# Distance stage: how often two taps share a tile, and where

## The chip, the cores and the metric

The kernel runs on all 8 cores of one Trainium2 chip, two images on each core, with no exchange between cores. The metric is the device time of the slowest core in microseconds, as a median over runs.

## The reference, cut to what matters

Two layers of a metaformer on 16 images of 128 channels and 28 x 28 pixels. The change lies in the first operation of the first layer, a distance in place of a convolution:

```python
x = x + _L0_conv_ref(_ln_c(x), L0_conv_W)

def chunk_fn(wc):
    return jnp.sum(jnp.abs(wc[None, :, :, None] - P[:, None, :, :]), axis=2)
neg_l1 = -jax.lax.map(chunk_fn, Wch)
```

`P` holds the nine 3 x 3 taps of each of the 128 channels, `Wch` the 128 filters. For each image, filter and pixel, 128 x 9 absolute differences are added up. The value of the result is the negative of that sum (the other terms of the reference cancel in it). A spectral filter follows, then an ordinary convolution and a mixture of experts; the change doesn't touch them.

## The kernel before, in words

`layer0_distance` writes |w - p| as 2 max(w, p) - w - p. The sums of w and of p are formed apart and added once. What is left is, for every filter and tap, a tile of 128 channels x 2 images x 784 pixels with max(z, w), where z is the normalised image shifted by the tap and w one number per channel, and then its sum over the channels.

The 128 filters are four groups of 32 (`GROUPS`, `PER_GROUP`). One **step** is one tile of each group, four tiles. `tiles_of_group` (L94) lists a group's tiles: filter by filter, for each the nine taps in the order `TAP_ORDER`. The tiles of a step are shared between two engines:

- ScalarE makes a tile with one activation (L431): Relu(z - w), which is max(z, w) less w; a sign table written by GpSimd in `layer0_distance` (L398, runs from `act_runs`) sets the constant right.
- VectorE makes a tile with one maximum (L565).
- A **merged** tile holds two taps. VectorE makes the maximum for the first tap over the full frame (L568) and then, with a second instruction (L577), adds the maximum for the second tap to it. `MERGES` (L73) says at which filters this is done, and for which two taps: at positions 1 and 3 of every four filters, where a group's position is shifted by its number, `(g + j) % TURN`. A merged tile saves a group one tile, so four filters are 34 steps rather than 36, and all 32 filters are 272 steps.

`plan_steps` (L117) decides who makes which tile. It goes through the steps with two running sums, one for ScalarE and one for VectorE, adds what each is bound to do (a merged tile 0.93 + 1.70, a piece of other work 1.1) and gives each single tile to whoever would be done earlier. The plan is made for eight filters, and the eight after them have it again.

TensorE (L647 to L656) adds the four tiles of a step over the channels: for each of four quarters of the pixels one matmul per group with a selector as weights (L655), 16 in a step, each in the profile with two records, so 32. The four groups write to four strips of 32 rows. The accumulators stay in PSUM for the whole stage.

The tiles lie in `diff`, which has `SLOT_SETS` = 4 sets of four tiles. What sets the order is therefore this wait on VectorE, and the same one on ScalarE (L427, L428):

```python
if n >= SLOT_SETS:
    dve.wait_ge(set_free, n - SLOT_SETS + 1)
```

and on TensorE a wait for all tiles of its step (L647, L648). Each engine takes its steps in order.

In the first half other work lies between the steps. VectorE mixes the candidates of the spectral filter's matrices in four pieces, seven instructions each (`matrix_step`, L529 to L550), one piece per 34 steps (`matrix_place`, L111); ScalarE cuts three parts of each piece to a lower precision (L421). VectorE also adds up neighbours of the image (L502, steps 26 to 29) and signs of the filters (L524 to L527, steps 42 to 45); ScalarE copies for it (L423, L426). TensorE transforms a filter (L642, steps 20 to 44) and adds the images and constants (L628 to L632, steps 60 to 84).

Of the kernel before, what the change touches and what calls it, by code (L numbers as in the profile page):

```python
# [19 lines left out]
TAPS = 9  # L20
# [8 lines left out]
GROUPS = 4  # L29
PER_GROUP = C // GROUPS  # L30
# [39 lines left out]


TAP_ORDER = (4, 3, 5, 7, 1, 6, 8, 0, 2)
MERGES = {1: (3, 0), 3: (5, 2)}  # L73
TURN = GROUPS
STEPS_PER_TURN = TURN * TAPS - len(MERGES)
STEPS = PER_GROUP // TURN * STEPS_PER_TURN
ACT_TILE, DVE_TILE, DVE_MERGE = 1.45, 0.93, 1.70
DVE_MATRIX, DVE_EXTRA = 1.1, 0.03

# [14 lines left out]
def tiles_of_group(g):  # L94

    out = []
    for j in range(PER_GROUP):
        base, merged = MERGES.get((g + j) % TURN, (None, None))
        out += [Tile(j, tap, merged if tap == base else None) for tap in TAP_ORDER if tap != merged]
    return out  # L100


MATRIX_AT = {8: 0, 10: 1, 12: 2, 14: 3, 16: 4, 22: 5, 28: 6}
CUT_AT = {19: 0, 25: 1, 31: 2}
PLAN_J = 2 * TURN
PLAN_STEPS = PLAN_J // TURN * STEPS_PER_TURN
FILTER_STEP, FILTER_EVERY = 20, 8
SUMS_STEP, EDGES_AT, SIGNS_STEP, EDGES_STEP = 26, 36, 42, 52


def matrix_place(n):  # L111

    piece, at = divmod(n, STEPS_PER_TURN)
    return (piece, at) if piece < PIECES else (None, None)


def plan_steps():  # L117

    steps = list(zip(*(tiles_of_group(g) for g in range(GROUPS))))
    for first in range(0, STEPS, 2 * PLAN_STEPS):  # L120
        act, dve = 0.0, 0.0
        for n in range(first, first + PLAN_STEPS):
            tiles = steps[n]
            dve += DVE_EXTRA
            if matrix_place(n)[1] in MATRIX_AT:
                dve += DVE_MATRIX
            for t in tiles:
                if t.merged is not None:
                    dve += DVE_TILE + DVE_MERGE
            for t in tiles:  # L130
                if t.merged is None:
                    t.on_act = act + ACT_TILE <= dve + DVE_TILE
                    if t.on_act:
                        act += ACT_TILE
                    else:
                        dve += DVE_TILE
            for t, same in zip(steps[n + PLAN_STEPS], tiles):
                t.on_act = same.on_act
    return steps


DISTANCE_STEPS = plan_steps()


def act_runs():

    on = {(t.j, t.tap, g) for tiles in DISTANCE_STEPS for g, t in enumerate(tiles) if t.on_act and t.j // PLAN_J % 2 == 0}
    runs = []
    for j, tap, g in sorted(on):
        if (j, tap, g - 1) not in on:  # L150
            stop = g
            while (j, tap, stop) in on:
                stop += 1
            runs.append((slice(j, j + PLAN_J + 1, PLAN_J), tap, slice(g, stop)))
    return runs


# [131 lines left out]
def layer0_distance(nc, dram, const, gates, x, fp, parts_stored, mat, mat_in):  # L289
# [6 lines left out]
    with ExitStack() as ctx:  # L296
# [90 lines left out]
        @block.gpsimd  # L387
        def _(pool):
            pool.memset(z[:, :, 0:1], 0.0).then_inc(framed, 1)
            pool.memset(z[:, :, T + 1:T + 2], 0.0).then_inc(framed, 1)  # L390
            pool.memset(selectors[:], 0.0).then_inc(tables_ok, 1)
            pool.wait_ge(tables_ok, 1)
            pool.memset(selectors[:, 0:PER_GROUP * PER_GROUP:PER_GROUP + 1], -2.0).then_inc(tables_ok, 1)
            pool.memset(ones[:], 1.0).then_inc(ones_ok, 1)
            pool.memset(signed[:], 1.0).then_inc(tables_ok, 1)
            pool.wait_ge(tables_ok, 3)
            for filters, tap, gs in act_runs():
                v = pool.memset(signed[:, filters, tap, gs], -1.0)  # L398
            v.then_inc(tables_ok, 1)

        @block.scalar
        def _(act):
# [10 lines left out]
            for n, tiles in enumerate(DISTANCE_STEPS):  # L413
                piece, at = matrix_place(n)
                if at in CUT_AT:

                    part = CUT_AT[at]
                    act.wait_ge(combined, MATRIX_STEPS * piece + 5 + part)
                    if piece and part == 0:
                        act.wait_ge(parts_stored, 16 * piece)  # L420
                    act.activation(mpart[:, part], ab[:], ACT.Copy).then_inc(cut, 1)  # L421
                if n == SUMS_STEP - 1:
                    act.activation(row3[:], z[:, :, 1:1 + T], ACT.Copy).then_inc(sum_copied, 1)  # L423
                if n == SUMS_STEP + 2:
                    act.wait_ge(summed, 2)
                    act.activation(box[:], row3[:], ACT.Copy).then_inc(sum_copied, 1)  # L426
                if n >= SLOT_SETS:  # L427
                    act.wait_ge(set_free, n - SLOT_SETS + 1)  # L428
                for g, t in enumerate(tiles):
                    if t.on_act:  # L430
                        act.activation(placed(n, g, t), image(t), ACT.Relu, bias=neg[:, t.j, t.tap, g:g + 1]).then_inc(act_tile, 1)  # L431
            act.wait_ge(constants_taken, 1)
            act.wait_ge(set_free, STEPS)
            for q in range(0, QUARTERS, 2):
# [3 lines left out]
        def _(dve):  # L438
# [90 lines left out]
            def matrix_step(piece, i):  # L529

                done = MATRIX_STEPS * piece + i
                if i == 0:
                    dve.wait_ge(cand_in, 16 * (piece + 1))
                if done:
                    dve.wait_ge(combined, done)
                if i == 0:
                    v = dve.tensor_scalar(total[:], cand[:, 0], wts[:, 0:1], None, ALU.mult)
                elif i < N_OPT:
                    v = dve.scalar_tensor_tensor(total[:].rearrange("p a c -> p (a c)"), cand[:, i].rearrange("p a c -> p (a c)"),
                                                 wts[:, i:i + 1], total[:].rearrange("p a c -> p (a c)"), ALU.mult, ALU.add)  # L540
                elif i == N_OPT:
                    if piece:
                        dve.wait_ge(cut, 3 * piece)
                    dve.tensor_tensor(ab[:, 0], total[:, 0], total[:, 1], ALU.add)
                    v = dve.tensor_tensor(ab[:, 1], total[:, 0], total[:, 1], ALU.subtract)
                else:
                    part = i - N_OPT - 1
                    dve.wait_ge(cut, 3 * piece + part + 1)
                    v = dve.tensor_tensor(ab[:], ab[:], mpart[:, part], ALU.subtract)
                v.then_inc(combined, 1)  # L550
# [3 lines left out]
            for n, tiles in enumerate(DISTANCE_STEPS):  # L554
# [33 lines left out]
                if n == EDGES_STEP + 2:  # L588
# [3 lines left out]
                    dve.tensor_copy(edge_sum[:].rearrange("p (g j) -> p j g", g=GROUPS),  # L592
                                    fp[2][0:RG, 0:C].rearrange("p (j g) -> p j g", g=GROUPS)).then_inc(constants_taken, 1)
                piece, at = matrix_place(n)
                if at in MATRIX_AT:
                    matrix_step(piece, MATRIX_AT[at])
            dve.wait_ge(set_free, STEPS)
            for q in range(1, QUARTERS, 2):
# [3 lines left out]
        def _(pe):  # L602
# [9 lines left out]
            for n, tiles in enumerate(DISTANCE_STEPS):  # L612
# [36 lines left out]
                for q in range(QUARTERS):  # L649
                    b, h = divmod(q, 2)  # L650
                    for g, t in enumerate(tiles):
# [3 lines left out]
                        mm = pe.matmul(to, selectors[:, t.j * PER_GROUP:(t.j + 1) * PER_GROUP], at,  # L655
                                       start=(n == 0), stop=(n == STEPS - 1), skip_group_check=True)  # L656
                mm.then_inc(set_free, 1)
# [952 lines left out]
```

## Time and profile before

| | |
|---|---|
| median of 3 runs | 1133.84 us (1133.36 to 1134.2) |
| profiled execution | 1132.97 us |
| its span, slowest core | 1131.1 us (the eight cores: 1127.5 to 1131.1) |
| granted TensorE clock, mean of the span | 0.978 to 0.983 |
| distance stage, first to last tile matmul | 21.3 to 746.2 us |

The spans leave out what lies around the first and the last instruction, here 1.9 us. A page of the profile gives the busy time of each engine, the costliest groups of instructions, and what ended the idle time ahead of them. Busy is the time in which at least one instruction of the engine is under way; instructions of ScalarE and VectorE overlap by about a tenth of a microsecond, so the mean duration of one times its count is more than the busy time, and what one costs is read from start to start. Step boundaries are counted off: step n begins with the record 32 n of L655.

### The profile page before, as it was taken

The numbers are of one execution on the slowest core, as the hardware profiler recorded it, in microseconds if no ns is written. First come the engines' busy times: TensorE is split into PE (matmuls) and PEld (weight loads), VectorE is DVE, ScalarE is ACT, GpSimd is POOL, SyncE is SP. The second block draws the span as 40 slices with busy tenths as digits, with TensorE's granted clock in tenths as the row PEclk, the third lists the DMA queues.
The fourth block names the chain that finished last, engine by engine and source line by source line (L and its number), as shares of the span: only waits on it lengthen the run. The fifth ranks groups of instructions, "written<-read, shape, count | busy, mean of one in ns | idle before, by whom it ended". The sixth has DMA issues, their size and how long they took to land. (4 is left out here: it accounts for less than half of the span.)

```text
span 1131.1 us, 28619 instructions; the slowest of 8 cores (1127.5 to 1131.1 us)
## 1 busy us (share of the span) xinstructions
PE 1076.3 (95%) x12865; PEld 584.4 (52%) x12865; DVE 908.9 (80%) x1127; ACT 873.5 (77%) x834; POOL 24.4 (2%) x220
## 2 busy tenths in 40 slices
PE   6998989999998999999999999988999999989896
PEld 4544647554543436545545545555555555545542
DVE  6999999999999999999999999956766666603311
ACT  5999999999999999999999999945656555500210
POOL 2000000000000000000000000010000000200010
PEclk8998999999999999999999999998999999989998
DMA  6001300400310095000000000033011101269996
GB/s 174 2 23 45 82 2 1 104 2 2 62 43 1 21 197 113 2 1 2 2 2 2 2 2 1 2 94 131 5 32 33 53 11 49 53 168 342 349 299 208
DMA packets 28324, 76.82 MB, mean 68 GB/s; under 512 B 4192, under 2 KB 14402, under 8 KB 26202
## 3 DMA queue, kind: packets, MB, share of 16 engines
q1 hardware_dynamic: 27066, 73.07, 22.7%
q8 instruction: 102, 1.67, 0.6%
q0 software_dynamic: 704, 1.21, 0.4%
q10 hardware_dynamic: 432, 0.70, 0.2%
q14 instruction: 20, 0.16, 0.0%
HBM read 65.52 MB, written 9.44 MB: 66 GB/s over the span
## 5 line engine op out<-in xcount | busy, mean ns | idle before, releaser
L655 PE MATMUL a_acc<-a_diff,a_selectors 128*32 128x378 f32 (+3 forms) x8704 | 697.2, 481 | 20.1 <-ACT a_diff L431 13.6
L431 ACT ACTIVATE a_diff<-a_z,a_neg 128x1512 f32<-128x1512 f32 (+2 forms) x486 | 701.4, 1563 | 9.5 <-PE a_acc L655 5.1
L655 PEld LDWEIGHTS a_acc<-a_diff,a_selectors 128*32 128x32 f32 x8704 | 366.6, 111 | 348.4 <-issue 208.7
L565 DVE TENSOR_SCALAR a_diff<-a_z,a_w 128x1458 f32<-128x1458 f32 (+2 forms) x538 | 498.8, 993 | 8.2 <-PE a_acc L655 6.9
L987 PEld LDWEIGHTS bm_gp<-h_hats,k_mat 128*128 128x128 bf16 x2048 | 94.3, 98 | 78.7 <-ACT h_gf L1080 37.5
L987 PE MATMUL bm_gp<-h_hats,k_mat 128*128 128x96 bf16 (+1 forms) x2048 | 113.2, 208 | 3.8 <-PEq L673 3.7
L577 DVE SCALAR_TENSOR_TENSOR a_diff<-a_z,a_w,a_diff 128x1512 f32<-128x1512 f32 x64 | 114.6, 1791 | 1.1
L1080 ACT ACTIVATE bm_gf<-bm_gp 128x384 f32<-128x384 f32 (+1 forms) x128 | 58.2, 496 | 45.2 <-PE bm_gp L987 44.9
L1048 DVE COPY bm_gf<-bm_gp 128x384 f32<-128x384 f32 (+1 forms) x128 | 67.2, 562 | 32.0 <-PE bm_gp L987 31.4
L1048 DVE COPY h_gf<-bm_gp 128x384 f32<-128x384 f32 (+1 forms) x128 | 66.5, 561 | 32.8 <-PE bm_gp L987 32.6
L1080 ACT ACTIVATE h_gf<-bm_gp 128x384 f32<-128x384 f32 (+1 forms) x128 | 56.7, 495 | 37.1 <-PE bm_gp L987 37.0
L568 DVE TENSOR_SCALAR a_diff<-a_z,a_w 128x1568 f32<-128x1568 f32 x64 | 66.2, 1034 | 2.0 <-PE a_acc L655 1.9
L1016 PE MATMUL bm_yp<-bm_gf,bm_uc 128*32 128x512 f32 (+2 forms) x544 | 56.5, 494 | 0.0
L1016 PE MATMUL bm_yp<-h_gf,bm_uc 128*32 128x512 f32 (+2 forms) x544 | 55.3, 494 | 0.0
L1145 PE MATMUL cc_inv<-k_mat 96*128 96x392 f32 (+1 forms) x64 | 24.8, 554 | 4.5 <-DMA k_mat<-in_idft 4.5
L267 ACT ACTIVATE k_px<-cc_xpad 128x392 f32<-128x392 f32 x4 | 2.1, 530 | 31.4 <-DVE cc_xpad L277 31.2
L267 ACT ACTIVATE k_px<-cr_z 128x392 f32<-128x392 f32 x4 | 2.1, 530 | 30.0 <-DVE cr_z L277 29.6
L1183 DVE TENSOR_TENSOR k_mat<-cc_inv,k_mask 128x392 f32<-128x392 f32 x4 | 2.2, 562 | 28.5 <-PE cc_inv L1145 28.4
L1169 PE MATMUL cc_inv<-cc_xpad,cc_w 128*128 128x392 f32 x72 | 23.9, 493 | 1.2 <-DVE cc_xpad L282 1.2
L1145 PEld LDWEIGHTS cc_inv<-k_mat 96*128 96x128 f32 (+1 forms) x64 | 13.7, 216 | 16.0 <-issue 9.7
L1471 DVE COPY k_px<-ce_op 128x512 f32<-128x512 f32 x4 | 2.8, 692 | 22.8 <-PE ce_op L1440 22.8
L1193 DVE SCALAR_TENSOR_TENSOR k_x<-cc_inv,cc_bias,k_x 128x392 f32<-128x392 f32 x4 | 2.5, 626 | 21.3 <-PE cc_inv L1169 21.3
(226 smaller groups left out, 437.3 us busy)
## 6 DMA issues: line engine op xcount, KB each, us to landing
k_w1a<-in_w SPq DMA_DIRECT2D x10, 2048.0 KB, 21.9
k_mat<-in_mat SPq DMA_DIRECT2D x4, 2048.0 KB, 15.6
k_mat<-scratch_mat_parts SPq DMA_DIRECT2D x16, 512.0 KB, 20.0
k_mat<-in_w SPq DMA_DIRECT2D x4, 2048.0 KB, 44.9
scratch_mat_parts<-k_mat SPq DMA_DIRECT2D x4, 768.0 KB, 7.0
scratch_utab<-h_gf SPq DMA_DIRECT2D x5, 576.0 KB, 6.4
bm_uc<-scratch_utab SPq DMA_DIRECT2D x5, 576.0 KB, 4.2
k_mat<-in_idft SPq DMA_DIRECT2D x2, 1274.0 KB
```

Source lines behind the costliest of these rows:

```text
L267: act.activation(grid(self.sq[:, q]), self.inner(q), ACT.Square).then_inc(self.squared, 1)
L431: act.activation(placed(n, g, t), image(t), ACT.Relu, bias=neg[:, t.j, t.tap, g:g + 1]).then_inc(act_tile, 1)
L565: dve.tensor_scalar(placed(n, g, t), image(t), scalar, None, ALU.max).then_inc(dve_tile, 1)
L568: dve.tensor_scalar(tile(n, g), z[:, :, t.dx:t.dx + T], scalar, None, ALU.max).then_inc(dve_tile, 1)
L577: dve.scalar_tensor_tensor(under, z[:, :, dx:dx + T - W], w[:, t.j, t.merged, g:g + 1], under, ALU.max, ALU.add)\
L655: mm = pe.matmul(to, selectors[:, t.j * PER_GROUP:(t.j + 1) * PER_GROUP], at, start=(n == 0), stop=(n == STEPS - 1), skip_group_check=True)
L987: mm = pe.matmul(gp[:, q % GB, e * 2 * nf:(e + 1) * 2 * nf], mat[:, odd, q * EQ + e], sp_["hats"][:, odd].rearrange("p (r f) -> p r f", r= ...
L1016: mm = pe.matmul(yp[RG * g:RG * (g + 1), y, columns], table[:, quad, ri, YR // 2 * odd:YR // 2 * odd + YR], matrices[:, columns.start // w ...
L1048: copy(out, gp[:, q % GB, 0:EQ * 2 * nf].rearrange("p (e f) -> p e f", e=EQ)).then_inc(g_taken, 1)
L1080: take(act, lambda o, i: act.activation(o, i, ACT.Copy), 0, g_act, y_act)
L1145: return pe.matmul(inv[2 * k + p][:, 0:HALF], ys[0:used, n, B * p + k], idft[0:used, n, p], start=(n == 0), stop=(n == last))
L1169: mm = pe.matmul(acc[q][:, 0:HALF], w[:, tap], xpad[:, b, r0:r0 + ROWS, dx:dx + W], start=(tap == 0), stop=(tap == TAPS - 1))
```

## The change

It is in the tables and the plan alone; the instructions are the same ones. `MERGES` is now two tables over eight filters, one for the first 16 filters of a group and one for the last 16, and the shift between groups is two filters (`(j + 2 * g) % TURN`). In the first half three of eight filters have a merged tile (69 steps for eight filters), in the second four of eight (68 steps). That makes 56 merged tiles in place of 64 and 274 steps in place of 272. `plan_steps` takes turns of eight filters as they come now, and shares the tiles between ScalarE and VectorE by the same rule and costs. The pieces of matrix work stay 34 steps apart (`MATRIX_EVERY`). The other lines of the kernel have moved down by one.

```diff
--- before.py
+++ after.py
@@ -70,10 +70,11 @@
 
 
 TAP_ORDER = (4, 3, 5, 7, 1, 6, 8, 0, 2)
-MERGES = {1: (3, 0), 3: (5, 2)}
-TURN = GROUPS
-STEPS_PER_TURN = TURN * TAPS - len(MERGES)
-STEPS = PER_GROUP // TURN * STEPS_PER_TURN
+TURN = 2 * GROUPS
+MERGES = {0: (3, 0), 3: (5, 2), 6: (3, 0)}, {1: (3, 0), 3: (5, 2), 5: (3, 0), 7: (5, 2)}
+TURNS = PER_GROUP // TURN
+TURN_STEPS = [TURN * TAPS - len(MERGES[2 * i // TURNS]) for i in range(TURNS)]
+STEPS = sum(TURN_STEPS)
 ACT_TILE, DVE_TILE, DVE_MERGE = 1.45, 0.93, 1.70
 DVE_MATRIX, DVE_EXTRA = 1.1, 0.03
 
@@ -95,31 +96,31 @@
 
     out = []
     for j in range(PER_GROUP):
-        base, merged = MERGES.get((g + j) % TURN, (None, None))
+        base, merged = MERGES[2 * j // PER_GROUP].get((j + 2 * g) % TURN, (None, None))
         out += [Tile(j, tap, merged if tap == base else None) for tap in TAP_ORDER if tap != merged]
     return out
 
 
 MATRIX_AT = {8: 0, 10: 1, 12: 2, 14: 3, 16: 4, 22: 5, 28: 6}
 CUT_AT = {19: 0, 25: 1, 31: 2}
-PLAN_J = 2 * TURN
-PLAN_STEPS = PLAN_J // TURN * STEPS_PER_TURN
+MATRIX_EVERY = 34
 FILTER_STEP, FILTER_EVERY = 20, 8
 SUMS_STEP, EDGES_AT, SIGNS_STEP, EDGES_STEP = 26, 36, 42, 52
 
 
 def matrix_place(n):
 
-    piece, at = divmod(n, STEPS_PER_TURN)
+    piece, at = divmod(n, MATRIX_EVERY)
     return (piece, at) if piece < PIECES else (None, None)
 
 
 def plan_steps():
 
     steps = list(zip(*(tiles_of_group(g) for g in range(GROUPS))))
-    for first in range(0, STEPS, 2 * PLAN_STEPS):
+    for turn in range(0, TURNS, 2):
         act, dve = 0.0, 0.0
-        for n in range(first, first + PLAN_STEPS):
+        first, long = sum(TURN_STEPS[:turn]), TURN_STEPS[turn]
+        for n in range(first, first + long):
             tiles = steps[n]
             dve += DVE_EXTRA
             if matrix_place(n)[1] in MATRIX_AT:
@@ -134,7 +135,7 @@
                         act += ACT_TILE
                     else:
                         dve += DVE_TILE
-            for t, same in zip(steps[n + PLAN_STEPS], tiles):
+            for t, same in zip(steps[n + long], tiles):
                 t.on_act = same.on_act
     return steps
 
@@ -144,14 +145,14 @@
 
 def act_runs():
 
-    on = {(t.j, t.tap, g) for tiles in DISTANCE_STEPS for g, t in enumerate(tiles) if t.on_act and t.j // PLAN_J % 2 == 0}
+    on = {(t.j, t.tap, g) for tiles in DISTANCE_STEPS for g, t in enumerate(tiles) if t.on_act and t.j // TURN % 2 == 0}
     runs = []
     for j, tap, g in sorted(on):
         if (j, tap, g - 1) not in on:
             stop = g
             while (j, tap, stop) in on:
                 stop += 1
-            runs.append((slice(j, j + PLAN_J + 1, PLAN_J), tap, slice(g, stop)))
+            runs.append((slice(j, j + TURN + 1, TURN), tap, slice(g, stop)))
     return runs
```

Over the stage the plan gives:

| | ScalarE tiles | VectorE single tiles | merged tiles | steps |
|---|---|---|---|---|
| first 16 filters, before | 250 | 262 | 32 | 136 |
| first 16 filters, now | 248 | 280 | 24 | 138 |
| last 16 filters, before | 236 | 276 | 32 | 136 |
| last 16 filters, now | 236 | 276 | 32 | 136 |

VectorE in the second half, two filters, before (L565 a single tile, L568 and L577 the two instructions of a merged one; 1568, 56x27, 2x756 and 2x27x27 are the pixels of the middle tap, of taps at the side, above or below, and in the corners):

```order
L565 TENSOR_SCALAR a_diff<-a_z,a_w 128x1568 x2
L568 TENSOR_SCALAR a_diff<-a_z,a_w 128x1568
L565 TENSOR_SCALAR a_diff<-a_z,a_w 128x56x27
L577 SCALAR_TENSOR_TENSOR a_diff<-a_z,a_w,a_diff 128x2x756
L568 TENSOR_SCALAR a_diff<-a_z,a_w 128x1568
L565 TENSOR_SCALAR a_diff<-a_z,a_w 128x56x27
L577 SCALAR_TENSOR_TENSOR a_diff<-a_z,a_w,a_diff 128x2x756
L565 TENSOR_SCALAR a_diff<-a_z,a_w 128x2x756 x5
L565 TENSOR_SCALAR a_diff<-a_z,a_w 128x2x27x27 x7
```

The same place now (L566, L569 and L578 are the lines that were L565, L568 and L577):

```order
L566 TENSOR_SCALAR a_diff<-a_z,a_w 128x1568 x3
L569 TENSOR_SCALAR a_diff<-a_z,a_w 128x1568 x2
L578 SCALAR_TENSOR_TENSOR a_diff<-a_z,a_w,a_diff 128x2x756 x2
L569 TENSOR_SCALAR a_diff<-a_z,a_w 128x1568 x2
L578 SCALAR_TENSOR_TENSOR a_diff<-a_z,a_w,a_diff 128x2x756 x2
L566 TENSOR_SCALAR a_diff<-a_z,a_w 128x2x756 x3
L566 TENSOR_SCALAR a_diff<-a_z,a_w 128x2x27x27 x7
```

Before, each of two neighbouring steps holds one merged tile and one single tile for VectorE; now each of the two holds two merged tiles and no single one, and the filter after it holds none.

VectorE at the start of the stage, steps 1 and 2, before (L482 and L483 are a small gate computed beside):

```order
L568 TENSOR_SCALAR a_diff<-a_z,a_w 128x1568
L577 SCALAR_TENSOR_TENSOR a_diff<-a_z,a_w,a_diff 128x2x756
L482 TENSOR_TENSOR k_hard<-k_mat,a_col 128x1
L483 TENSOR_TENSOR a_col<-a_col,k_hard 128x1
L568 TENSOR_SCALAR a_diff<-a_z,a_w 128x1568
L565 TENSOR_SCALAR a_diff<-a_z,a_w 128x56x27
L577 SCALAR_TENSOR_TENSOR a_diff<-a_z,a_w,a_diff 128x2x756
```

Now:

```order
L569 TENSOR_SCALAR a_diff<-a_z,a_w 128x1568 x2
L578 SCALAR_TENSOR_TENSOR a_diff<-a_z,a_w,a_diff 128x2x756 x2
L483 TENSOR_TENSOR k_hard<-k_mat,a_col 128x1
L484 TENSOR_TENSOR a_col<-a_col,k_hard 128x1
L566 TENSOR_SCALAR a_diff<-a_z,a_w 128x56x27
```

The merged tile that step 2 held is in step 1 now; step 2 asks one single tile of VectorE.

## Rows read from the trace of the kernel before

**Rows 1.** The page, busy time of each engine.
```profile
PE 1076.3 (95%) x12865; PEld 584.4 (52%) x12865; DVE 908.9 (80%) x1127; ACT 873.5 (77%) x834; POOL 24.4 (2%) x220
```

**Rows 2.** Busy time by stretches: the stage's quarters of 68 steps.
```profile
core 1: us, PE busy (x) PEld busy (x) DVE busy (x) ACT busy (x) POOL busy (x), PEclk, DMA share, GB/s
21.30:221.00 199.70, 189.48 (x2238) 108.79 (x2238) 198.76 (x218) 194.32 (x137) 0.00 (x0) 0.97 0.16 38
221.00:403.30 182.30, 177.94 (x2189) 84.39 (x2192) 176.68 (x178) 180.50 (x129) 0.00 (x0) 1.00 0.11 27
403.30:575.20 171.90, 171.60 (x2180) 90.28 (x2176) 168.82 (x171) 171.90 (x120) 0.00 (x0) 1.00 0.22 45
575.20:746.20 171.00, 171.00 (x2180) 90.34 (x2172) 162.46 (x164) 164.50 (x115) 0.00 (x0) 1.00 0.01 2
```

**Rows 3.** Groups of instructions, 440 to 740 us, tile lines alone.
```profile
line engine op names shapes xcount | busy us, mean ns | idle before us <-releasers
L431 ACT ACTIVATE a_diff<-a_z,a_neg 128x1512 f32<-128x1512 f32 (+2 forms) x209 | 300.7, 1591 | 0.0
L655 PE MATMUL a_acc<-a_diff,a_selectors 128*32 128x378 f32 (+3 forms) x3824 | 300.6, 477 | 0.0
L565 DVE TENSOR_SCALAR a_diff<-a_z,a_w 128x1458 f32<-128x1458 f32 (+2 forms) x242 | 223.4, 994 | 1.8 <-PE a_acc L655 1.2
...
L577 DVE SCALAR_TENSOR_TENSOR a_diff<-a_z,a_w,a_diff 128x1512 f32<-128x1512 f32 x28 | 50.1, 1789 | 0.4
L568 DVE TENSOR_SCALAR a_diff<-a_z,a_w 128x1568 f32<-128x1568 f32 x28 | 28.9, 1032 | 1.3 <-PE a_acc L655 1.3
```

**Rows 4.** The same view, first half, 21.3 to 403.3 us.
```profile
L431 ACT ACTIVATE a_diff<-a_z,a_neg 128x1512 f32<-128x1512 f32 (+2 forms) x251 | 363.3, 1539 | 5.1 <-PE a_acc L655 5.1
L655 PE MATMUL a_acc<-a_diff,a_selectors 128*32 128x378 f32 (+3 forms) x4352 | 354.6, 484 | 19.8 <-ACT a_diff L431 13.5 <-DVE a_diff L577 4.8 <-DVE a_diff L565 1.3
```

**Rows 5.** Timeline of VectorE, 575 to 603 us.
```profile
start us, us, engine line op out<-in xcount [idle before <-releaser]
...
590.75 2.88 DVE L565 TENSOR_SCALAR a_diff<-a_z,a_w 128x1568 f32<-128x1568 f32 x3 [0.40 <-PE a_acc L655]
593.53 1.03 DVE L568 TENSOR_SCALAR a_diff<-a_z,a_w 128x1568 f32<-128x1568 f32 x1
594.48 1.00 DVE L565 TENSOR_SCALAR a_diff<-a_z,a_w 128x1512 f32<-128x1512 f32 x1
595.39 1.79 DVE L577 SCALAR_TENSOR_TENSOR a_diff<-a_z,a_w,a_diff 128x1512 f32<-128x1512 f32 x1
597.10 1.03 DVE L568 TENSOR_SCALAR a_diff<-a_z,a_w 128x1568 f32<-128x1568 f32 x1
```

**Rows 6.** Timelines at two waits of TensorE: 97 to 112 and 143 to 160 us.
```profile
104.12 8.14 PE L655 MATMUL a_acc<-a_diff,a_selectors 128*32 128x378 f32 x64 [4.03 <-ACT a_diff L431]
...
152.68 1.82 DVE L577 SCALAR_TENSOR_TENSOR a_diff<-a_z,a_w,a_diff 128x1512 f32<-128x1512 f32 x1
...
154.65 5.84 PE L655 MATMUL a_acc<-a_diff,a_selectors 128*32 128x378 f32 x52 [2.67 <-DVE a_diff L577]
```

**Rows 7.** Stretches of 20 us, columns as in rows 2.
```profile
40.00:60.00 20.00, 18.62 (x239) 10.93 (x232) 19.96 (x20) 20.00 (x15) 0.00 (x0) 1.00 0.01 2
...
100.00:120.00 20.00, 15.97 (x172) 7.97 (x172) 20.00 (x21) 20.00 (x15) 0.00 (x0) 0.83 0.58 109
...
140.00:160.00 20.00, 16.98 (x196) 7.86 (x192) 19.93 (x22) 18.55 (x14) 0.00 (x0) 0.91 0.01 2
...
360.00:380.00 20.00, 17.46 (x224) 7.23 (x220) 19.17 (x20) 20.00 (x15) 0.00 (x0) 1.00 0.01 2
```

## The prediction

> **What bounds the kernel now.** I read the page's busy times first, then the stretch of the distance stage by its quarters, then the groups of instructions in each half, then single steps in the timeline.
>
> Over the whole execution TensorE is busy 95%, VectorE 80%, ScalarE 77% [rows 1]; that average says little, because the change touches one stage, which lasts from 21 to 746 us. I cut it where the steps 0, 68, 136 and 204 begin and where the last one ends: 199.7, 182.3, 171.9 and 171.0 us for 68 steps each [rows 2]. In the last two quarters TensorE is busy all the time; in the first two it is not, while VectorE (198.76 of 199.70 us) and then ScalarE (180.50 of 182.30 us) are nearly full. So the stage has two regimes.
>
> In the second half, between 440 and 740 us, the 3824 matmuls of the line that adds tiles into the accumulators have 0.0 us of idle time before them [rows 3]. A step is 32 such records, so 119.5 steps pass in 300 us: **2.51 us a step, and TensorE sets the pace**. The other two have next to no slack: VectorE's tile instructions stand idle 1.8 + 0.4 + 1.3 = 3.5 us of 300, ScalarE's 0.0 [rows 3]. In the first half TensorE's same line has 19.8 us of idle time, 13.5 of it released by ScalarE and 6.1 by VectorE [rows 4]; there the feeding engines set the pace, because VectorE also combines the matrices and ScalarE also cuts them.
>
> What couples them is the four tile sets: neither engine may begin step n before TensorE has ended step n-4. So the feeding engines are never more than four steps ahead, however fast they are.
>
> **The change part by part, second half.** For 136 steps the counts do not change: 236 tiles on ScalarE, 276 single and 32 merged tiles on VectorE, before and after. Only the order moves. Before, a step holds at most one merged tile, two such steps follow one another, and VectorE does little else in them. Now the four groups are two filters apart, every odd filter merges in all four groups at once, and two steps in a row hold **two merged tiles each**; this happens at every second filter, 8 times in the second half (the order of VectorE, in the section on the change).
>
> Price of one such pair of steps, from start to start in the timeline of VectorE [rows 5]: a full-frame maximum ahead of another instruction is 594.48 - 593.53 = 0.95 us, a merging instruction 597.10 - 595.39 = 1.71 us. A step with two is 2 x 0.95 + 2 x 1.71 = 5.32 us, the pair 10.64 us. Before, its two steps held 568, 565, 577 twice: 2 x (0.95 + 0.91 + 1.71) = 7.1 us. The last instruction ends 0.08 us after the next could start (1.79 long against 1.71), and TensorE starts 0.15 us after its end (152.68 + 1.82 = 154.50, TensorE 154.65 [rows 6]). So the second step's tiles are with TensorE at least 10.87 us after the set for the first came free. In that time TensorE has four steps to do, 4 x 2.51 = 10.04 us, and then it needs them. It waits at least 0.83 us, even if VectorE comes with its full lead, as it does now and then (at 590.75 it waits 0.40 us for TensorE to free a set [rows 5]). The signal from TensorE to VectorE and the start of an emptied TensorE come on top; no row has them alone. From below they are nothing, and some of the 0.23 us of hand-offs could even lie beside work (0.6 us a pair in all); from above, VectorE may be half a microsecond short of its full lead (1.5 us a pair). I take 1.0, near the lower end, because the sum of rows gives 0.83 without them. **8 x 1.0 = +8.0 us** (bounds +4.8 to +12).
>
> Nothing gives this back: between two pairs TensorE is at its own 2.51 us a step, and what VectorE gains while TensorE waits ends at the four sets. ScalarE gets three or four tiles of one step behind a pair (4 x 1.44 = 5.8 us, by 300.7 us for 209 [rows 3]); it stands up to four steps ahead then, so this hides behind TensorE's 10 us. If that lead were gone, it would show as a wait for ScalarE one step after VectorE's.
>
> **First half.** Eight merges are undone. VectorE: 32 merged tiles become 24, 262 single ones 280; 18 x 0.92 (223.4 us for 242 [rows 3]) = +16.6 us, 8 x (0.95 + 1.71) = -21.3 us, together -4.7 us. ScalarE: 250 tiles become 248, -2.9 us. TensorE: 136 steps become 138, +5.0 us. TensorE has 19.8 us of idle time there, most of it behind ScalarE, which sets the end of the half with 180.50 us of 182.30 busy [rows 2, 4]. So its 5.0 us fill time in which it now waits, and the half would end earlier by ScalarE's 2.9 us, if ScalarE lost nothing. It will lose something: it already waits 5.1 us for sets to come free [rows 4], and a TensorE with more to do frees them later. I take **-1.5 us**; the bounds are -2.9 (ScalarE alone) and +5.0 (none of TensorE's waiting goes). The first merged step now asks two merges of VectorE at once, 5.3 us instead of 2.7, with nothing made ahead; that is a later step 1, made good by step 68, since VectorE has 2.4 us less in each quarter.
>
> The pieces of matrix work keep their distance of 34 steps, so their VectorE and ScalarE instructions stay as many. The 24 additional small memsets of GpSimd lie at the start, and their result is asked for only at step 42: nothing, as long as the first 100 us cover them. Everything behind the stage is the same instructions and starts later by the sum.
>
> **Sum.** -1.5 + 8.0 = +6.5 us. The profiled execution took 1132.97 us (span 1131.1), 0.9 below the median of 1133.84; it would go to 1139.5, the median to **1140.3 us** (+0.6%).
>
> **Rivals.**
> *The pairs are absorbed.* If a pair of steps cost VectorE under some 9.8 us (10.04 less the hand-offs), it would fit into four steps of TensorE and the second half would not move; with ScalarE's -2.9 us in the first, 1130.9 us, faster. For it: the first half's counts do fall on both feeding engines, and before the change such neighbours (7.1 us) cause no wait in 300 us [rows 3]. Against it: 10.64 us is four instructions of known length twice. Chance 0.06, half of it within 0.2% (2.3 us, about what a measurement can tell from no change).
>
> *The clock falls at each wait.* The rows show it after long ones: with 4.0 us without matmuls at 104 us the granted clock of the stretch is 0.83, and after 2.7 us at 155 us it is 0.91, that is 9% of 20 us = 1.8 us lost at the lower level, 1.2 in place of 2.4 GHz [rows 6, 7]. But the stretch from 40 to 60 us, with 1.4 us not busy, and even that from 360 to 380, with 2.5 us, were granted 1.00 on this core [rows 7]. Waits of 1 us are on that side. If each of eight cost 1.8 us more, +14.4 us: 1154.7. The Trainium skill, "TensorE: Matmul & The Clock Gate", section "HAM oscillation — how this bites in real kernels", says that a wait which comes back in each pass of a loop can drop the clock each time. By that rule the time would be this rival's; the rows above agree for the long waits alone. Chance 0.06; one or two such falls lie in my range.
>
> *The first half gives nothing.* If TensorE's waits there come from single steps (bursts of two merges, ScalarE's extra copies) and stay, its 5.0 us come on top: 1133.84 + 5.0 + 8.0 = 1146.8. For it: two thirds of the 19.8 us are waits for ScalarE, which loses only two tiles. Against it: these waits are for an engine that is full, so two steps more fill them. Chance 0.09.
>
> *The change does not do what it says* is excluded by the order: the doubled rows stand there.
>
> **How the numbers follow.** Forecast 0.77, rivals 0.06, 0.06 and 0.09, something else 0.02. The low end takes the pairs at 0.6 us with -1.5 us in the first half, +3.3: 1137.1. The high end takes 1.5 us a pair and nothing from the first half, +12: 1145.8. Slower by over 0.2% are the forecast but for its lowest part, the clock and the first half: 0.90. Within 0.2%: 0.06. Faster: 0.04.
>
> **What would show it.** Right: TensorE's line of tiles has about 8 us of idle time between 410 and 750 us, released by the merging instruction in eight waits of about 1 us, some 44 us apart; the granted clock is 1.00 there; step 138 begins 1 to 2 us before step 136 did; VectorE's timeline shows two maxima and two merges, twice, in 10.6 us. Wrong: no such waits (then the sets hide the pairs), a clock below 1.00 in the second half, or idle time of TensorE in the first half that stays at 20 us.

## The result, and the profile after

The changed kernel takes **1140.55 us** (median of its four runs) against 1133.6 us for the kernel before on the same chip, a ratio of 1.0057 with a 95% interval of 1.0038 to 1.0077: slower by 0.6%. The profiled execution took 1139.3 us, with a span of 1137.5 us on its slowest core.

The stage can be measured more sharply than the whole: counted off from the first tile matmul to the last, it lasts 725.2 us before (median of the eight cores; 724.6 to 725.4) and 731.2 us now (731.1 to 731.4). In some executions, one of the change's four among them (1216.19 us; the median of the other three is 1140.26), cores ran at a lower granted clock and took longer (in the profiles of e1, e3 and e10 below only behind the stage), so that some totals have wide intervals and the stage's length stands beside them. What lies behind the stage varies by several microseconds from core to core in one execution: in the profile after, core 0 needs 379 us for it and core 7 386 us.

The page's first line, which answers to [rows 1], hardly moves:

```profile
PE 1077.7 (95%) x12929; PEld 580.5 (51%) x12929; DVE 903.7 (79%) x1129; ACT 873.9 (77%) x832; POOL 24.9 (2%) x244
```

The stage by its quarters of eight filters, columns as in [rows 2]:

```profile
20.00:218.30 198.30, 188.78 (x2274) 108.92 (x2278) 195.90 (x218) 193.36 (x136) 0.00 (x0) 0.98 0.17 42
218.30:400.30 182.00, 180.07 (x2228) 93.15 (x2224) 173.27 (x179) 179.45 (x128) 0.00 (x0) 1.00 0.14 32
400.30:575.70 175.40, 171.71 (x2181) 82.73 (x2177) 167.94 (x169) 173.37 (x121) 0.00 (x0) 1.00 0.18 39
575.70:751.30 175.60, 171.92 (x2180) 85.00 (x2172) 163.68 (x165) 164.96 (x114) 0.00 (x0) 1.00 0.01 2
```

The first two quarters are a little shorter although each has a step more, 69 for 68. The tile lines of that half, 20.0 to 400.3 us, answer to [rows 4]; TensorE's idle time there is 16.7 us, before it was 19.8:

```profile
L432 ACT ACTIVATE a_diff<-a_z,a_neg 128x1512 f32<-128x1512 f32 (+2 forms) x249 | 360.9, 1537 | 3.9 <-PE a_acc L656 3.9
L656 PE MATMUL a_acc<-a_diff,a_selectors 128*32 128x378 f32 (+3 forms) x4420 | 356.4, 481 | 16.7 <-ACT a_diff L432 10.5 <-DVE a_diff L578 5.0 <-DVE a_diff L566 1.0
```

The last two quarters are longer by 3.5 and 4.6 us, with nearly the same busy time of TensorE (171.7 and 171.9 us, before 171.6 and 171.0): most of what came on top is idle time. The groups from 440 to 740 us say what it waits for; they answer to [rows 3]:

```profile
L432 ACT ACTIVATE a_diff<-a_z,a_neg 128x1512 f32<-128x1512 f32 (+2 forms) x204 | 295.7, 1543 | 6.4 <-PE a_acc L656 6.3
L656 PE MATMUL a_acc<-a_diff,a_selectors 128*32 128x378 f32 (+3 forms) x3722 | 294.2, 478 | 6.5 <-DVE a_diff L578 4.9 <-ACT a_diff L432 1.6
L566 DVE TENSOR_SCALAR a_diff<-a_z,a_w 128x1458 f32<-128x1458 f32 (+2 forms) x234 | 215.0, 994 | 9.9 <-PE a_acc L656 9.9
...
L578 DVE SCALAR_TENSOR_TENSOR a_diff<-a_z,a_w,a_diff 128x1512 f32<-128x1512 f32 x28 | 48.9, 1789 | 0.0
L569 DVE TENSOR_SCALAR a_diff<-a_z,a_w 128x1568 f32<-128x1568 f32 x28 | 27.7, 1033 | 1.9 <-PE a_acc L656 1.9
```

TensorE, which had no idle time here, has 6.5 us, and at the same time the two engines that feed it stand idle **more** than before (VectorE 11.8 us in place of 3.5, ScalarE 6.4 in place of 0.0), waiting for TensorE. Each waits for the other: that fits a buffer that is too short for a burst, not an engine that is too slow. The merging instruction and the maximum ahead of it are as many as before (28 and 28) and as long (1789 and 1033 ns, before 1789 and 1032).

One pair in the timeline of VectorE, 415 to 432 us:

```profile
415.73 1.99 DVE L566 TENSOR_SCALAR a_diff<-a_z,a_w 128x1568 f32<-128x1568 f32 x2 [0.45 <-PE a_acc L656]
418.18 1.98 DVE L569 TENSOR_SCALAR a_diff<-a_z,a_w 128x1568 f32<-128x1568 f32 x2 [0.46 <-PE a_acc L656]
420.07 3.49 DVE L578 SCALAR_TENSOR_TENSOR a_diff<-a_z,a_w,a_diff 128x1512 f32<-128x1512 f32 x2
423.48 1.97 DVE L569 TENSOR_SCALAR a_diff<-a_z,a_w 128x1568 f32<-128x1568 f32 x2
425.38 3.49 DVE L578 SCALAR_TENSOR_TENSOR a_diff<-a_z,a_w,a_diff 128x1512 f32<-128x1512 f32 x2
428.78 3.73 DVE L566 TENSOR_SCALAR a_diff<-a_z,a_w 128x1512 f32<-128x1512 f32 x4
```

VectorE comes with its full lead: it waits 0.46 us for TensorE to free the set. Then it works without a pause for 428.78 - 418.18 = 10.60 us, and its last instruction ends at 428.87. TensorE, from 425 to 480 us and from 500 us to the end:

```profile
429.01 42.94 PE L656 MATMUL a_acc<-a_diff,a_selectors 128*32 128x378 f32 x544 [0.83 <-DVE a_diff L578]
473.16 7.17 PE L656 MATMUL a_acc<-a_diff,a_selectors 128*32 128x378 f32 x88 [1.21 <-DVE a_diff L578]
...
516.93 42.95 PE L656 MATMUL a_acc<-a_diff,a_selectors 128*32 128x378 f32 x544 [0.82 <-ACT a_diff L432]
560.70 42.94 PE L656 MATMUL a_acc<-a_diff,a_selectors 128*32 128x378 f32 x544 [0.83 <-DVE a_diff L578]
604.47 42.94 PE L656 MATMUL a_acc<-a_diff,a_selectors 128*32 128x378 f32 x544 [0.82 <-DVE a_diff L578]
648.62 42.94 PE L656 MATMUL a_acc<-a_diff,a_selectors 128*32 128x378 f32 x544 [1.21 <-DVE a_diff L578]
692.39 42.95 PE L656 MATMUL a_acc<-a_diff,a_selectors 128*32 128x378 f32 x544 [0.82 <-ACT a_diff L432]
736.15 15.18 PE L656 MATMUL a_acc<-a_diff,a_selectors 128*32 128x378 f32 x192 [0.82 <-DVE a_diff L578]
```

Eight waits, one per pair, with exactly 17 steps (544 records) of uninterrupted work between them (the second line is cut short by the end of its window). Two are put down to ScalarE. That is the releaser's guess: counted off by the plan, ScalarE's last tile of the step that begins at 516.93 us was done at 512.56, and VectorE's merge ends at 516.79 us, 0.14 us ahead of the matmul, as in the other six.

Two waits are longer, 1.21 us. VectorE at the first of them, 459 to 473 us:

```profile
459.49 2.93 DVE L566 TENSOR_SCALAR a_diff<-a_z,a_w 128x1568 f32<-128x1568 f32 x3 [0.45 <-PE a_acc L656]
462.33 1.98 DVE L569 TENSOR_SCALAR a_diff<-a_z,a_w 128x1568 f32<-128x1568 f32 x2
```

In the step ahead of the pair it makes three full-frame tiles here, ahead of the pair shown above two; so it comes to the pair 0.38 us later after the set is free (0.45 us in place of 0.07) and has no wait of its own.

### The profile page after: what moved, and what is told of

Its sections match the earlier page's. It is cut to its first block and busy times, and to the rows that moved or that the text cites. A ratio compares the mean times of both kernels' runs of the same rounds, so it can differ in the third digit from the quotient of the medians.

```text
span 1137.5 us, 28777 instructions; the slowest of 8 cores (1131.5 to 1137.5 us)
## 1 busy us (share of the span) xinstructions
PE 1077.7 (95%) x12929; PEld 580.5 (51%) x12929; DVE 903.7 (79%) x1129; ACT 873.9 (77%) x832; POOL 24.9 (2%) x244
## 3 DMA queue, kind: packets, MB, share of 16 engines
q0 software_dynamic: 704, 1.21, 0.4%
## 5 line engine op out<-in xcount | busy, mean ns | idle before, releaser
L656 PE MATMUL a_acc<-a_diff,a_selectors 128*32 128x392 f32 (+3 forms) x8768 | 699.6, 479 | 24.1 <-ACT a_diff L432 12.1
L656 PEld LDWEIGHTS a_acc<-a_diff,a_selectors 128*32 128x32 f32 x8768 | 362.6, 110 | 358.9 <-issue 215.2
L566 DVE TENSOR_SCALAR a_diff<-a_z,a_w 128x1458 f32<-128x1458 f32 (+2 forms) x556 | 514.0, 995 | 19.8 <-PE a_acc L656 19.4
L578 DVE SCALAR_TENSOR_TENSOR a_diff<-a_z,a_w,a_diff 128x1512 f32<-128x1512 f32 x56 | 98.4, 1790 | 0.1
L569 DVE TENSOR_SCALAR a_diff<-a_z,a_w 128x1568 f32<-128x1568 f32 x56 | 56.0, 1034 | 4.9 <-PE a_acc L656 4.8
L1194 DVE SCALAR_TENSOR_TENSOR k_x<-cc_inv,cc_bias,k_x 128x392 f32<-128x392 f32 x4 | 2.5, 626 | 21.3 <-PE cc_inv L1170 21.3
```

What stands on the lines that cost most here:

```text
L566: dve.tensor_scalar(placed(n, g, t), image(t), scalar, None, ALU.max).then_inc(dve_tile, 1)
L569: dve.tensor_scalar(tile(n, g), z[:, :, t.dx:t.dx + T], scalar, None, ALU.max).then_inc(dve_tile, 1)
L578: dve.scalar_tensor_tensor(under, z[:, :, dx:dx + T - W], w[:, t.j, t.merged, g:g + 1], under, ALU.max, ALU.add)\
```

## The experiments

Lengths in the table are medians over the eight cores of each profile, by counted steps; the first half is up to the first step of filter 16 of a group, the second from there to the end of the last matmul. Where a kernel was timed twice, the total is that of the second time; the lengths are those of the first for e1 and of the second for e9. e8, e10 and e12 ran once or twice, and their stages alone are compared.

| kernel | steps | first half | second half | stage | total, and ratio to before |
|---|---|---|---|---|---|
| before | 272 | 382.2 | 343.0 | 725.2 | 1133.6 |
| the change | 274 | 380.1 | 351.1 | 731.2 | 1140.55, 1.0057 (1.0038 to 1.0077) |
| e1, again as e14: first half of it | 274 | 380.1 | 343.0 | 723.1 | 1132.94, 0.9992 (0.9982 to 1.0001) |
| e2: second half of it | 272 | 381.9 | 351.3 | 733.1 | 1.0036 (0.9972 to 1.01) |
| e3: pairs two steps apart | 274 | 380.7 | 342.1 | 722.8 | 1.0036 (0.9969 to 1.0103) |
| e5: four merges in a step | 274 | 380.1 | 381.8 | 761.9 | 1174.49, 1.032 (1.0223 to 1.0418) |
| e12: three tile sets | 274 | 384.1 | 382.0 | 766.0 | not compared |
| e8: first half bunched | 272 | 389.6 | 342.1 | 731.7 | not compared |
| e10: three of eight, spread | 274 | 381.6 | 343.0 | 724.6 | not compared |
| e9, again as e13: spread further | 272 | 373.2 | 339.7 | 712.9 | 1124.06, 0.9914 (0.9900 to 0.9927) |

**Which half costs: e1 and e2.** The shift between groups is made a pair, one for each half; e1 has `SHIFT = 2, 1`, e2 has `SHIFT = 1, 2` and the second table of `MERGES` in both halves.

```diff
+SHIFT = 2, 1
-        base, merged = MERGES[2 * j // PER_GROUP].get((j + 2 * g) % TURN, (None, None))
+        base, merged = MERGES[2 * j // PER_GROUP].get((j + SHIFT[2 * j // PER_GROUP] * g) % TURN, (None, None))
```

> The first half is as in the change (three of eight filters, shift of two), the second half has the merged tiles where they were before (four of eight, shift of one, at most one in a step). Theory (a pair of steps with two merged tiles each costs VectorE more than four sets can hide): the eight waits of TensorE in the second half go, step 138 begins about 2 us before step 136 did, the stage ends 2 us earlier than before: about 1131.6 us. Rival (the two additional steps, 5 us of TensorE, are what the change costs): they are still there, about 1139.

> The first half as before (64 merged tiles and 272 steps in all), the second half as in the change. Theory (pairs): eight waits of about 1 us behind the merging instruction, +8 us, about 1141.8, above the change itself by the 2 us that its first half gives. Rival (additional steps): as many steps as before, so 1133.6.

The second half of e1 is that of before to a tenth, 343.0 us, with the two additional steps in its first half; that of e2 is within 0.2 us that of the change, 351.3 us, without any additional step. TensorE's line from 440 to 740 us, first e1:

```profile
L657 PE MATMUL a_acc<-a_diff,a_selectors 128*32 128x378 f32 (+3 forms) x3824 | 300.7, 477 | 0.0
```

then e2:

```profile
L657 PE MATMUL a_acc<-a_diff,a_selectors 128*32 128x378 f32 (+3 forms) x3723 | 294.1, 478 | 6.6 <-DVE a_diff L579 4.9 <-ACT a_diff L433 1.6
```

So the rival, that the two additional steps are the cost, is out, and the order of the second half alone costs 8.1 to 8.3 us. The totals of both have intervals that hold 1 (e1 was at 0.9971, 0.9907 to 1.0036), so this rests on the stage. Timed again, e1 is at 0.9992:

> The same kernel as e1_first_half_only, timed again for its interval. By the traces the stage is 2.1 us shorter than before: theory 1131.5 us, ratio 0.998. Rival (nothing is left of it in the total): 1.000.

The interval, 0.9982 to 1.0001, holds the 2.1 us of the stage at its lower end (0.998) and nothing at its upper end. The gain in the stage is sure, that it reaches the total in full is not shown.

**Is it the neighbourhood: e3.** Only the order of the taps changes, so that the two bases of merged tiles, taps 3 and 5, are no longer neighbours:

```diff
-TAP_ORDER = (4, 3, 5, 7, 1, 6, 8, 0, 2)
+TAP_ORDER = (4, 3, 7, 1, 5, 6, 8, 0, 2)
```

> The change with the order of the taps 4, 3, 7, 1, 5, 6, 8, 0, 2: the two steps with two merged tiles each are no longer neighbours, there are two steps between them; all counts are the same. Theory (pairs): one such step is 5.3 us of VectorE against four steps of TensorE, 10 us, so the waits in the second half go, about 1131.5. Rival (each step with two merged tiles costs, wherever it stands, because VectorE is slower or TensorE waits for it): about 1140, with eight to sixteen waits left.

TensorE's and VectorE's lines from 440 to 740 us:

```profile
L656 PE MATMUL a_acc<-a_diff,a_selectors 128*32 128x378 f32 (+3 forms) x3824 | 300.6, 477 | 0.0
...
L566 DVE TENSOR_SCALAR a_diff<-a_z,a_w 128x1458 f32<-128x1458 f32 (+2 forms) x242 | 222.1, 996 | 2.9 <-PE a_acc L656 2.7
```

Every step with two merged tiles is still there (VectorE's timeline shows two maxima and two merges from 428.84 to 434.15 us, 5.31 us), all counts are those of the change, and the waits are gone: 342.1 us for the second half, 0.9 less than before. The rival, that a step with two merged tiles costs wherever it stands, is out. The total's interval, 0.9969 to 1.0103, decides nothing.

**How the wait grows: e5 and e12.** In e5 `SHIFT = 2, 4` brings all four merged tiles into one step. In e12 the change has `SLOT_SETS = 3`.

> The change with a shift of four in the second half: all four groups merge the same pair of taps in one step, so VectorE makes four merged tiles there; counts as in the change. Theory (pairs, by the size of the lead): 10.64 us in one step, for which three steps of TensorE, 7.5 us, are ahead: waits of 3.1 to 3.5 us, 8 times, +27 us on the first half's -2: about 1159. If the clock falls at waits of this length, as it did in the first half before, up to 1.8 us more each: up to 1173, with granted clock under 1.00 after 410 us. Rival (VectorE's total work or the count of merged tiles decides): 1140.

> The change with three tile sets in place of four. Theory (the pair of steps must fit into the steps that the sets allow ahead): 10.87 us against three steps, 7.5 us, so eight waits of about 3.4 us in place of 1.0: second half about 370 us in place of 351, and up to 14 us more if the clock falls at each. Rival (the sets are not what limits VectorE): 351 us.

TensorE in e5, 425 to 480 us, then two stretches of 20 us of it (columns as in rows 2):

```profile
429.37 47.18 PE L657 MATMUL a_acc<-a_diff,a_selectors 128*32 128x378 f32 x576 [3.38 <-DVE a_diff L579]
479.81 0.53 PE L657 MATMUL a_acc<-a_diff,a_selectors 128*32 128x378 f32 x4 [3.27 <-DVE a_diff L579]
```

```profile
440.00:460.00 20.00, 20.00 (x260) 10.02 (x256) 17.66 (x20) 18.57 (x14) 0.00 (x0) 1.00 0.01 2
...
480.00:500.00 20.00, 20.00 (x236) 9.71 (x232) 16.82 (x19) 18.45 (x14) 0.00 (x0) 0.91 0.01 2
```

and TensorE's line in e12, 440 to 740 us:

```profile
L656 PE MATMUL a_acc<-a_diff,a_selectors 128*32 128x378 f32 (+3 forms) x3452 | 281.6, 488 | 19.2 <-DVE a_diff L578 12.3 <-ACT a_diff L432 6.9
```

and the waits of one of its pairs in the timeline:

```profile
430.12 2.75 PE L656 MATMUL a_acc<-a_diff,a_selectors 128*32 128x378 f32 x32 [0.52 <-DVE a_diff L578]
435.42 42.10 PE L656 MATMUL a_acc<-a_diff,a_selectors 128*32 128x378 f32 x512 [2.55 <-DVE a_diff L578]
```

In e5 the eight waits are 3.27 to 3.59 us, 27 us together: 3.1 to 3.5 had been worked out for three steps ahead of 10.6 us of VectorE. In e12 a wait of this size did not come in one piece: TensorE waits 0.5 us (0.9 at two pairs) for the first step of a pair and 2.55 for the second, 3.1 to 3.5 a pair and 25 us together. So the size follows the sets, but the expectation of eight single waits was wrong. The second halves are 39 us longer than before. The remaining 12 and 14 us fit the clock for the most part: after many of these waits a stretch of 20 us is granted 0.91, so that 0.09 x 20 = 1.8 us are lost each time, and over the whole second half it is 0.96 or 0.97 on every core of both. So the rival of the clock was real as a mechanism; it came with waits of 2.55 to 3.59 us and not with those of 0.8 to 1.2.

**What the first half gains from: e10 and e8.** Both have the second half of before. e10 has `SHIFT = 1, 1`, the first half with three of eight filters merged and a shift of one; e8 has `SHIFT = 2, 1` and the table with four of eight in both halves.

> The second half as before; in the first half three of eight filters merged as in the change (56 merged tiles, 274 steps), but with the shift of one, so never more than one merged tile in a step unless two groups happen to meet. Theory of the prediction (the first half gains because ScalarE and VectorE have less to do): 380.1 us, as in the change. Rival (the gain is from where the merges stand, at the first steps and at the waits near 100 and 150 us): about 382 us, as before.

> The second half as before; in the first half four of eight filters merged as before (64 merged tiles, 272 steps), but with the shift of two, so two steps in a row hold two merged tiles each. Theory (arrangement counts in the first half too): the pairs meet a VectorE that also mixes matrices and has no lead, so the first half lasts longer than the 382.2 us of before, by 2 to 4 us. Rival (in the first half only the totals of the engines count, which are those of before): 382.2 us.

e10 lasts 381.6 us there, 0.6 less than before, not 2.1. Up to the ninth filter it is as early as the change (198.4 and 198.3 us, before 199.9); after that it loses, 183.2 us for the second quarter against 181.8 in the change and 182.3 before. e8 is 7.4 us slower, more than the 2 to 4 expected. TensorE's line in its first half, core 7:

```profile
L657 PE MATMUL a_acc<-a_diff,a_selectors 128*32 128x378 f32 (+3 forms) x4352 | 357.6, 489 | 24.2 <-DVE a_diff L579 15.2 <-ACT a_diff L433 8.6
```

Before, [rows 4], VectorE's merges account for 4.8 us of 19.8. The waits at the pairs are uneven: three of the eight cost 3.1 to 4.4 us, all in the first 46 steps, where VectorE has the most other work, and two none. That VectorE has no lead at the three is argued, not tried alone. The waits are 4.4 us more than before; the granted clock of the half is also lower here, 0.96 to 0.98 against 0.98 to 0.99, which can account for part of the other 3 us.

**A version that beats both: e9 and e13.** Merged pairs of taps are chosen with the middle tap too (4 with the tap above it, 1), other positions, another order of the taps, and five of eight filters merged in the second half:

```diff
-TAP_ORDER = (4, 3, 5, 7, 1, 6, 8, 0, 2)
+TAP_ORDER = (4, 1, 0, 2, 7, 8, 6, 5, 3)
+SHIFT = 7, 2
-MERGES = {0: (3, 0), 3: (5, 2), 6: (3, 0)}, {1: (3, 0), 3: (5, 2), 5: (3, 0), 7: (5, 2)}
+MERGES = {5: (3, 0), 6: (4, 1), 7: (4, 1)}, {2: (3, 0), 3: (5, 2), 4: (4, 1), 5: (3, 0), 7: (4, 1)}
-ACT_TILE, DVE_TILE, DVE_MERGE = 1.45, 0.93, 1.70
+ACT_TILE, DVE_TILE, DVE_MERGE = 1.51, 0.96, 1.68
```

> A version that should beat both: other positions and pairs of taps in both halves, the pairs of the middle tap and the tap above it (4, 1) used too, another order of the taps, five of eight filters merged in the second half and three in the first, 272 steps, plan costs 1.51, 0.96, 1.68. Theory: VectorE's work per four steps never exceeds four steps of TensorE in the second half for long, and one merge more per eight filters saves TensorE there 2.5 us per eight filters; stage about 715 us in place of 725, total about 1124. Rival (TensorE's pace or another engine holds it): 1131 to 1134.

> The same kernel as e9_spread_more, timed again, since the first timing left its interval across 1. By the traces the stage is 10 to 12 us shorter than before on every core; theory: the same in the total, about 1123 us, ratio 0.991. Rival (the time behind the stage takes it back): ratio 0.997 or more.

The first timing, 0.9954 (0.9868 to 1.0041), was inconclusive; the second gives 0.9914 (0.9900 to 0.9927), 1124.06 us against 1133.41. Its lines of TensorE and ScalarE from 440 to 730 us:

```profile
L433 ACT ACTIVATE a_diff<-a_z,a_neg 128x1512 f32<-128x1512 f32 (+2 forms) x203 | 291.8, 1531 | 0.0
L657 PE MATMUL a_acc<-a_diff,a_selectors 128*32 128x378 f32 (+3 forms) x3683 | 290.1, 477 | 0.8 <-DVE a_diff L567 0.8
```

By the table 8.9 us come from the first half and 3.3 from the second, where 134 steps are left for TensorE in place of 136. But 2.5 of the 8.9 only lie ahead of the count: in this version step 0 already holds two merged tiles, so that TensorE's first tile matmul follows the first tile instruction by 5.6 us, in all other kernels here by 3.15. From the first tile instruction the stage is 9.9 us shorter, and the total 9.4. Which of the four edits gives how much was not tried.

## Why the prediction was right

*The size and its sign.* +6.5 us were forecast; the median moved by 6.95 us, without the longest run by 6.7, and the stage by 6.0.

*Second half, +8.0.* Measured +8.1 us, by the way that was forecast. At six of the eight pairs, by the trace of core 7, VectorE begins 0.07 us after TensorE has freed the set and needs 10.69 us to the end of its last instruction, and TensorE starts 0.15 us after that: 10.9 us, while its own four steps last 10.07. The difference is the wait, 0.82 or 0.83 us. At the other two pairs VectorE is 0.38 us short of its full lead, which the upper bound had foreseen. The eight waits are 7.36 us. The step ahead of a wait is longer as well, 2.72 to 2.75 us where it takes 2.54 in e3, 0.2 us a pair; what that is was not tried, and the prediction had no row for it. With it a pair costs 1.0 us at six places and 1.4 at two, 9.0 us against the 342.1 of e3. That the sum is 8.1 all the same is in part luck: the second half of the kernel before is 0.9 us longer than that of e3, most of it in steps 136 to 139, where TensorE waits for ScalarE, and the change has nothing of this. The step of the argument that nothing gives the time back holds: the 17 steps between two waits take 42.94 us, and 17 steps take 42.76 in e3, which has no waits.

*ScalarE's bursts behind the pairs.* They stay hidden, as said: no wait of TensorE follows in the steps behind a pair.

*First half, -1.5.* Measured -2.1, but the reason given is only half of it. The two steps more are 5.0 us of TensorE, but its idle time fell by 3.1 only; its matmuls were also a little shorter (481 ns, 484 in [rows 4]). That fewer merges relieve VectorE fits the first quarter, which is 1.6 us shorter in the change and 1.4 in e10. That ScalarE's two tiles less decide the end of the half is refuted by e10, which has as few and ends 1.5 us later. By counted steps e10 loses 1.1 us of this in steps 112 to 117 and 0.3 in steps 121 to 123. By its plan step 113 asks a merge of VectorE and three tiles of ScalarE, in the change no merge and two tiles. So where tiles and merges lie counts there too; which tile's place does it was not tried.

*The clock.* It stayed at 1.00 in the second half on all cores. Waits of 0.8 to 1.2 us do not lower it here, those of 3.3 to 3.6 us in e5 and of 2.55 us in e12 do, though not each time on every core. In the first half, from 100 to 120 us, it is 1.00 on four cores of the change and 0.84 to 0.91 on the other four, though all eight have the same wait of 3.3 us there; before it is 0.83 to 0.91 on all eight, behind one of 4.0 us. That is not where the first half's gain comes from: within the change the half lasts 380.0 to 380.3 us with such a fall and 380.0 to 380.1 without. The Trainium skill, "TensorE: Matmul & The Clock Gate", section "HAM oscillation — how this bites in real kernels", tells of a kernel that waits about 3 to 5 us for data in each pass of its loop and begins each pass at the lower clock. The trace of e5 agrees for most of its waits; those of the change come back eight times too, but are shorter than the ones that the section tells of, and its trace shows no fall in the second half. So the prediction's "by that rule" went further than what it cites.

*The pairs are absorbed; the first half gives nothing.* Neither came.

## What to carry to other kernels

Balance over a long stretch is not enough between engines that share a few buffers: work the burst out against the lead. Here 10.6 us of one engine and 0.2 us of hand-offs stood against four steps of 2.51 us, and the excess came out as a wait each time, at equal counts. A planner that adds up costs over eight filters doesn't see it; one line, another order of the taps, takes it away. When producer and consumer both wait for each other more than before, look for a burst that outruns the buffers.

## What was not expected of the hardware

The pace is steadier than I had thought: the second half came out at 343.0 to 343.1 us on all eight cores of before, e1 and e10 and at 351.1 us on all eight of the change, where the wait at a given pair is alike to 0.02 us on all cores. So an effect of 1 us, 0.1% of the total, can be read from a stage even where the totals of the same kernel differ by 1%.
